# Edge stage of a graph-attention kernel: the steps of a chain of maxima and the work behind it, placed one to a half-pair

## What was changed

The chain's steps, two to a half-pair on TensorE before, are one to a half-pair: carrying rows, the fills and scans, joining, tops and gaps, and the rescaling move by one to three half-pairs. Weightings, one-hot compares, sums and collects come at every second half-pair, those of the last three or four pairs in the following period. The stores (`flush`) and the load of the marks follow.

```diff
--- before.py
+++ after.py
@@ -990,8 +990,8 @@
                 stt(cur[:, j, :], cur[:, j - 1, :] if j else resc[:, :], keep[:, bass.ds(c * PPS + j, 1)], pa[g][:, 0:RW],
                     ALU.mult, ALU.add).then_inc(curred[j], 1)
 
-            COLLECT, COLLECT_LATE = {8: 0, 10: 1, 11: 2, 13: 3}, {0: 4, 1: 5, 3: 6}
-            HOT = {3: 0, 5: 1, 8: 2, 10: 3, 11: 4, 12: 5, 13: 6}
+            COLLECT, COLLECT_LATE = {9: 0, 11: 1, 13: 2}, {1: 3, 3: 4, 5: 5, 7: 6}
+            HOT, HOT_LATE = {5: 0, 8: 1, 10: 2, 12: 3}, {0: 4, 2: 5, 4: 6}
 
             def period(b, par, ahead=True, front=True, back=True, late=True):
 
@@ -1013,11 +1013,15 @@
                         if q == 1:
                             run_forward(c)
                         elif q == 2:
+                            carry_rows(c, was)
+                        elif q == 3:
                             fill(c)
-                        elif q == 3:
+                        elif q == 4:
                             join_rows(c, was)
-                        elif q == 4:
+                        elif q == 5:
                             tops(c)
+                        elif q == 8:
+                            rescale(c)
                         elif q in COLLECT:
                             collect(c, was, COLLECT[q])
                     if front:
@@ -1027,16 +1031,14 @@
                     if back:
                         if q == 0:
                             keep_end(c, was)
-                        elif q == 1:
-                            carry_rows(c, was)
-                        elif q == 2:
+                        elif q == 3:
                             run_back(c)
-                        elif q == 4:
+                        elif q == 5:
                             gaps(c)
-                        elif q == 5:
-                            rescale(c)
                         if q in HOT:
                             node_hot(c, was, HOT[q])
+                    if late and q in HOT_LATE:
+                        node_hot(b - 2, par, HOT_LATE[q])
                 if front:
                     linear_part(b, par)
 
@@ -1110,7 +1112,7 @@
             def period(b, par, ahead=True, back=True, late=True):
 
                 at = values(sp, 0, span(b * PPS + 3, PPS + 4 if ahead else 4))
-                first = (b - 1) * PPS - (4 if late else 0)
+                first = (b - 1) * PPS - (5 if late else 0)
                 for m in range(PPS):
                     if m + 3 < PPS:
                         load_stack(b, par, m + 3, at[m])
@@ -1120,21 +1122,13 @@
                         load_low(b + 1, m, at[m + 4])
                         load_rec(b + 1, m, at[m + 4])
                     if m == 0 and back:
-                        to = values(sp, 2, span(first, 7 if late else 3))
-                    if m == 0 and late:
-                        flush(b - 2, 3, to[0])
-                    elif m == 1 and late:
-                        flush(b - 2, 4, to[1])
-                        flush(b - 2, 5, to[2])
-                    elif m == 2:
+                        to = values(sp, 2, span(first, 7 if late else 2))
+                    if m < 5 and late:
+                        flush(b - 2, m + 2, to[m])
+                    elif m >= 5 and back:
+                        flush(b - 1, m - 5, to[m - 7])
+                    if m == 3:
                         load_marks(b)
-                        if late:
-                            flush(b - 2, 6, to[3])
-                    elif m == 5 and back:
-                        flush(b - 1, 0, to[-3])
-                        flush(b - 1, 1, to[-2])
-                    elif m == 6 and back:
-                        flush(b - 1, 2, to[-1])
 
             sp.wait_ge(setup, marks["ready"])
             for j in range(PPS):
@@ -1151,9 +1145,9 @@
                 period(i * 2 + 2, 0)
                 period(i * 2 + 3, 1)
             period(LAST, 0, ahead=False)
-            to = values(sp, 2, span(LAST * PPS - 4, PPS + 4))
-            for k in range(PPS + 4):
-                flush(LAST - 1 + (k + 3) // PPS, (k + 3) % PPS, to[k])
+            to = values(sp, 2, span(LAST * PPS - 5, PPS + 5))
+            for k in range(PPS + 5):
+                flush(LAST - 1 + (k + 2) // PPS, (k + 2) % PPS, to[k])
             for j in range(PPS):
                 sp.wait_ge(flushed[j], 16 * (NSB + 1))
 
@@ -1232,23 +1226,25 @@
                     pe.wait_ge(assembled, c + 1)
                     nc.tensor.transpose(pc[0:R, turned_at:turned_at + P], lg[:, par, :], ident[:, :])\
                         .then_inc(logits_turned, 1)
+                elif q == 1:
                     pe.wait_ge(run, c + 1)
                     nc.tensor.transpose(pc[0:1, row_at:row_at + R], fwd[:, P - 1:P], ident[0:R, 0:R])\
                         .then_inc(run_turned, 1)
-                elif q == 1:
+                elif q == 2:
                     pe.wait_ge(carried, c + 1)
                     pe.sem_inc(ticks_pe, 1)
                     nc.tensor.transpose(pc[0:R, col_at:col_at + 1], line[:, 0, :], ident[0:1, 0:1])\
                         .then_inc(carry_turned, 1)
+                elif q == 3:
                     pe.wait_ge(back, c + 1)
                     nc.tensor.transpose(pc[0:1, row_at:row_at + R], bwd[:, 0:1], ident[0:R, 0:R])\
                         .then_inc(back_turned, 1)
-                elif q == 2:
+                elif q == 4:
                     pe.wait_ge(joined, c + 1)
                     pe.sem_inc(ticks_pe, 1)
                     nc.tensor.transpose(pc[0:R, col_at + 1:col_at + 2], line[:, 1, :], ident[0:1, 0:1])\
                         .then_inc(join_turned, 1)
-                elif q == 3:
+                elif q == 6:
                     pe.wait_ge(marked, c + 1)
                     pe.wait_ge(hots[0], c + 1)
                     pe.wait_ge(fac_here, c + 1)
@@ -1259,7 +1255,7 @@
                     nc.tensor.transpose(pc[:, back_at:back_at + R], ex[:, :], ident[0:R, 0:R])
                     nc.tensor.transpose(pc[:, top_at:top_at + R], mk[:, :], ident[0:R, 0:R]).then_inc(mark_turned, 1)
 
-            SUMS = {7: 0, 8: 1, 10: 2, 11: 3, 12: 4, 13: 5}
+            SUMS, SUMS_LATE = {8: 0, 10: 1, 12: 2}, {0: 3, 2: 4, 4: 5, 6: 6}
 
             def period(b, par, ahead=True, front_=True, back=True, late=True):
 
@@ -1275,8 +1271,8 @@
                         front(b + 1, 1 - par, f - HPS, windows[PPS - 1])
                     if back:
                         chain(b - 1, 1 - par, q)
-                    if late and q == 1:
-                        gather_sums(b - 2, par, PPS - 1)
+                    if late and q in SUMS_LATE:
+                        gather_sums(b - 2, par, SUMS_LATE[q])
                     if back and q in SUMS:
                         gather_sums(b - 1, 1 - par, SUMS[q])
 
@@ -1319,11 +1315,13 @@
                                                     scale=row[:, at, D + h:D + h + 1])
                 last.then_inc(weighed[j], 1)
 
-            def chain(c, par):
+            def exponentials(c):
                 act.wait_ge(faced, c + 1)
                 nc.scalar.activation(fac[:, 0, 0:H], fac[:, 0, 0:H], ACT.Exp).then_inc(fac_here, 1)
                 act.wait_ge(gapped, c + 1)
                 nc.scalar.activation(ex[:, :], gap[:, :], ACT.Exp, scale=-1.0).then_inc(exped, 1)
+
+            def weights(c, par):
                 half = slice(S * par, S * par + S)
                 act.wait_ge(mark_turned, c + 1)
                 nc.scalar.copy(row[:, half, D:D + H], pc[:, back_at:back_at + R].rearrange("p (s h) -> p s h", h=H))\
@@ -1333,7 +1331,7 @@
                 nc.scalar.activation(scale[:, :], pc[:, fac_at:fac_at + 2 * H], ACT.Copy, bias=1.0)\
                     .then_inc(scale_here, 1)
 
-            WEIGH = {5: 0, 6: 1, 7: 2, 9: 3, 11: 4, 13: 5}
+            WEIGH, WEIGH_LATE = {7: 0, 9: 1, 11: 2, 13: 3}, {1: 4, 3: 5, 5: 6}
 
             def period(b, par, ahead=True, front=True, back=True, late=True):
                 for q in range(HPS):
@@ -1342,10 +1340,12 @@
                         edge_part(b, par, j)
                     elif front and q % 2 == 0 and ahead:
                         edge_part(b + 1, 1 - par, j - PPS)
-                    if late and q == 0:
-                        weigh(b - 2, par, PPS - 1)
-                    if back and q == 4:
-                        chain(b - 1, 1 - par)
+                    if late and q in WEIGH_LATE:
+                        weigh(b - 2, par, WEIGH_LATE[q])
+                    if back and q == 5:
+                        exponentials(b - 1)
+                    if back and q == 6:
+                        weights(b - 1, 1 - par)
                     if back and q in WEIGH:
                         weigh(b - 1, 1 - par, WEIGH[q])
 
```

## The computation

```python
e = x_l[src] + x_r[dst] + (ea @ W_e).reshape(-1, H, C)      # H = 4, C = 64
e = jnp.where(e > 0, e, NEG_SLOPE * e)
logits = jnp.einsum('ehc,hc->eh', e, att)
m = jax.ops.segment_max(logits, dst, num_segments=N)
a = jnp.exp(logits - m[dst])
denom = jax.ops.segment_sum(a, dst, num_segments=N)
out = jax.ops.segment_sum(x_l[src] * (a / denom[dst])[..., None], dst, num_segments=N)
```

## Where the time went without the edit

| what | value |
|---|---|
| time, median of 3 runs | 5141.65 us (5140.8 to 5142.95) |
| profiled execution | 5137.0 us |
| its span | 5135.2 us |
| VectorE busy over the span | 3575.1 us (70%) |
| TensorE busy | 3241.0 us (63%) |
| GpSimd busy | 3139.3 us (61%) |
| ScalarE busy | 2370.8 us (46%) |
| gathers (L1168, GpSimd), 1764 | 1894.2 us busy, 840.1 idle before them, of it 624.6 "issue" |

### Its profile

One profiled execution on the slowest core, in us unless ns is written; L12 is line 12 of the kernel. 1 busy time (PEld: TensorE's weight loads), 2 busy tenths in 40 slices (PEclk: granted clock), 3 DMA queues, 4 the chain that ended last, 5 costly groups with the idle time before them and its releaser, 6 DMA issues. The chain is left out here.

```text
span 5135.2 us, 76083 instructions
## 1 busy us (share of the span) xinstructions
PE 3241.0 (63%) x17666; PEld 2429.6 (47%) x17667; DVE 3575.1 (70%) x8376; ACT 2370.8 (46%) x8938; POOL 3139.3 (61%) x3024
## 2 busy tenths in 40 slices
PE   5662577777777777777777777435564564564520
PEld 2331455555555555555555555224454454453420
DVE  9995899999999999999999999483222222222228
ACT  3431366666666666666666666263211221221200
POOL 0000677777777777777677775265777777777760
PEclk8875799999999999999999999756777787787755
DMA  4434566666666666666666665373111121121155
GB/s 148 148 123 60 152 167 166 161 164 165 165 161 166 161 166 164 165 161 166 162 163 165 163 164 137 81 218 100 34 43 34 38 42 34 38 42 34 38 158 174
DMA packets 568234, 641.31 MB, mean 125 GB/s; under 512 B 170902, under 2 KB 492364, under 8 KB 568013
## 3 DMA queue, kind: packets, MB, share of 16 engines
q1 hardware_dynamic: 406301, 350.18, 25.4%
q0 software_dynamic: 124224, 251.64, 21.4%
q10 hardware_dynamic: 37488, 37.50, 2.2%
HBM read 485.78 MB, written 153.20 MB: 124 GB/s over the span
## 5 line engine op out<-in xcount | busy, mean ns | idle before, releaser
L1168 POOL DMA_INDIRECT gnn_row<-xlx,gnn_rec x1764 | 1894.2, 1074 | 840.1 <-issue 624.6
L1318 ACT ACTIVATE gnn_row<-gnn_row 128x64 f32<-128x64 f32 x7056 | 1727.4, 345 | 0.0
L1989 POOL DMA_INDIRECT gate_tg<-tab,gate_idx x1075 | 1046.7, 974 | 328.9 <-issue 327.3
L1225 PE MATMUL gnn_pa<-gnn_row,gnn_hot 128*128 128x281 f32 x3528 | 1056.6, 446 | 236.4 <-ACT gnn_row L1318 236.3
L1225 PEld LDWEIGHTS gnn_pa<-gnn_row,gnn_hot 128*128 128x128 f32 x3528 | 696.6, 208 | 485.1 <-ACT gnn_row L1318 316.1
L2031 PE MATMUL gate_pU<-xr_ab,gate_w 128*128 x1600 | 418.2, 421 | 615.4 <-ACT gate_hid L2081 593.8
L1211 PE MATMUL gnn_pz<-xr_ab,gnn_hot_t 128*128 x3528 | 720.1, 288 | 0.0
L2031 PEld LDWEIGHTS gate_pU<-xr_ab,gate_w 128*128 128x128 f32 x1600 | 340.5, 215 | 680.7 <-ACT gate_hid L2081 603.5
L886 DVE TENSOR_TENSOR gnn_z<-gnn_pz,gnn_row 128x512 f32<-128x512 f32 x882 | 599.5, 680 | 13.0 <-DMA gnn_row<-xlx,gnn_rec 7.5
L891 DVE SCALAR_TENSOR_TENSOR gnn_z<-gnn_z,gnn_att 128x512 f32<-128x512 f32 x882 | 597.5, 677 | 0.0
L896 DVE TENSOR_REDUCE gnn_lg<-gnn_z 128x8 f32<-128x512 f32 x882 | 593.5, 673 | 0.0
(11 more groups left out here) (387 smaller groups left out, 4098.6 us busy)
## 6 DMA issues: line engine op xcount, KB each, us to landing
acc<-gnn_cur SPq DMA_DIRECT2D x441, 140.5 KB
gnn_low<-g_low SPq DMA_DIRECT2D x441, 128.0 KB, 4.3
gnn_stk<-stack SPq DMA_DIRECT2D x441, 96.0 KB
gnn_row<-xlx,gnn_rec POOLq DMA_INDIRECT x1764
z<-gate_z ACTq DMA_DIRECT2D x100, 256.0 KB, 2.3
mix_z<-z SPq DMA_DIRECT2D x100, 256.0 KB, 7.5
stack<-front_cut SPq DMA_DIRECT2D x25, 768.0 KB, 4.6
gate_tg<-tab,gate_idx POOLq DMA_INDIRECT x1075
```

The costliest lines, as they stand in the source:

```text
L1168: pool.indirect_dma_start(out=row[:, S * par + G * j + t, 0:WL], out_offset=None, in_=xlx_d, in_offset=bass.IndirectOffsetOnAxis(ap=rec[:, ...
L1225: last = nc.tensor.matmul(pa[g][:, 0:RW], hot[:, g, t, :], row[:, S * par + G * j + t, :], start=(t == 0), stop=(t == G - 1))
L1318: last = nc.scalar.activation(row[:, at, cols], row[:, at, cols], ACT.Copy, scale=row[:, at, D + h:D + h + 1])
L1989: pool.indirect_dma_start(out=tg[:, u, w * TW:(w + 1) * TW], out_offset=None, in_=tab_d, in_offset=bass.IndirectOffsetOnAxis(ap=idx[:, u, ...
```

## Forecast, written ahead of the run

VectorE, working 39.3 of each 42.6 us period, was taken as the bound, with GpSimd's gathers next at 40.0. A period of about 40.2 gains 2.35 us x 62 = 146 us, so about 4996 us, range 4955 to 5080.

## Timing with the edit

Run time stayed within half a per cent, up by 0.22%.

| what | before | after |
|---|---|---|
| time, median of 15 runs each | 5141.95 us | 5153.19 us |
| ratio | | 1.0022, 95% interval 1.0014 to 1.003 |
| profiled execution, its span | 5137.0, 5135.2 us | 5154.32, 5152.2 us |

The kernel became slower by 0.2%. The forecast was 4996 us, with a range of 4955 to 5080.

A forecast was written before the change was run, and what follows sets the result against it.

The forecast's parts named there:

- What bounds the stage: Edge stage: VectorE is nearly full, busy 922.8 of 1000 us, working 39.3 us of each 42.6 us period.
- the 3.3 us to be won: VectorE's waiting per period in the edge stage, mostly collects on TensorE's sums; at most 204 us over some 62 periods.
- the 0.5 that was left for them: VectorE's collects: about 0.5 us of waiting stays, as sums of late pairs still stand right behind a chain step.
- The next limit: GpSimd's gathers, busy plus issue: 40.0 us for each superblock, at most 0.7 above VectorE's work.
- The strongest way to lose: TensorE's four sums behind chain steps each come late: 5.4 instead of 3.3 us a period, about 5270 us; slower had 0.08.

## Looking back

### Why the prediction was wrong

**What bounds the stage, and the 3.3 us to be won: right.** The prediction read from the trace before that VectorE works 39.3 of the 42.6 us of a period and waits 3.3, mostly for TensorE's sums. The changed kernel with its score reading one operand from PSUM ran a period of 40.5 us (1000 us x 14 / 346 half-pairs) and took 5020 us, close to the 40.2 and 4996 that were forecast. So the new order does remove most of those waits, and a gain of some 2.3% is there as long as the gathers keep up. That the time came so close is partly luck: two terms of the sum were off in opposite directions. The gathers, forecast as the limit with 40.0 us a period, needed only 28 x (0.994 + 0.304) = 36.3 us in that run, and the collects waited 1.3 us a period instead of the 0.5 that was left for them.

**The next limit: the step that failed.** The prediction took GpSimd's gathers at the price they had before, 1894.2 us busy plus 624.6 of issue over 63 superblocks, 40.0 us each, as if that price did not depend on what VectorE does. In the changed kernel the same 1764 gathers took 2139.8 plus 535.8, which is 42.5 us for each superblock: the period that the kernel had before. GpSimd went from 1.075 us a gather, with waits for TensorE, to 1.216 us and no wait at all, and the add on VectorE began to wait for gathered rows, 50.1 of 1000 us. The forecast price also had waiting in it: in the changed kernel, which has nothing but the fixed 0.304 us ahead of each gather, 1764 gathers have 536 us of issue, not 624.6. Without that waiting the old price is 38.6 us, so the new order raised it by 3.9. That the new limit falls almost exactly on the old period is, as far as the runs show, chance.

**The main cause of the outcome** is that a gather which begins while VectorE is in a score or a one-hot compare, each reading two operands from SBUF, waits until that ends before it does its own 0.95 us. The even spacing put the gathers in step with VectorE: of those that began in a score there were 175 instead of 116, and they took 1.56 us instead of 1.25, 77 of them over 1.55 us, held through a score and the compare behind it; before there was none of these. Three runs show it. With the score's second operand moved to PSUM and the order of VectorE's instructions kept, gathers that begin in a score took 0.96 us and the time fell from 5153 to 5020 us; the same edit to the kernel before, where GpSimd was not alone the limit, left 5134 against 5140. With the operands as they were and the compares moved away from the scores, the gather fell to 1.054 us and the time to 5050 us.

The Trainium skill, "SBUF — State Buffer", section "Who interferes with whom", states that a VectorE instruction with two SBUF inputs contends with a GpSimd instruction that reads SBUF. The trace agrees: 1.56 us with both inputs in SBUF, 0.96 with one of them in PSUM. That rule could have given the prediction its missing rival.

**The strongest way to lose, TensorE's late sums: real, but not what decided.** The prediction feared four stalls of 1.35 us a period. The changed kernel's collects waited 29.3 us in 1000 for the pairs after the first, 1.25 us a period (it had left 0.5). Some late sums are long, as TensorE's windows show, after (length, PE busy, granted clock, DMA):

```profile
2007.60:2009.60 2.00, 2.00 (x9) 1.00 0.72 165
...
2020.46:2023.80 3.34, 3.34 (x9) 0.56 0.77 171
2027.50:2029.50 2.00, 1.95 (x8) 1.00 0.83 160
...
2033.86:2037.40 3.54, 3.54 (x8) 0.55 0.72 194
```

Sums of one pair take about 2.0 us at a clock of 1.00 (the 2.4 GHz level) and 3.3 to 3.5 us at 0.56 and 0.55 (mostly at 1.2 GHz). Both slow ones came behind waits of TensorE for a chain step: 1.20 us idle ahead of the step before the first, and 1.06 us ahead of that before the second; the fast one at 2027.5 came behind such a wait too, 1.31 us, so the wait alone does not settle it. The collects' waiting was undersized by 0.75 us a period, 47 us over 62 periods. In the changed kernel it does not set the period, because GpSimd fills that without a gap. With the gathers freed it is what is left of the waiting: 1.3 us a period (32.9 us in 1000, 24.7 periods).

### What to carry to other kernels

When a change takes the waits out of a nearly full engine, price the next limit at what it will cost in the new order, not at its mean in the old one: here that mean hid two kinds of gathers, 0.95 us alone and up to 2.1 us against certain operations of another engine. Gathers on GpSimd next to VectorE operations with two SBUF operands can fall in step with them; look for two such operations back to back, and move them apart or put one of the operands into PSUM. No gather that began in the add, which reads one operand from PSUM, or in the sums, a reduction of one operand, was held in the kernels before and after.

### What the runs showed of the hardware that was not expected

A score that starts during a gather does not always hold it. In the kernel before, 57 gathers began in the sums (L896, one operand) with a score starting 0.24 to 0.60 us later; all took 0.94 to 0.96 us, and the scores were not held up either (no idle before them, 0.65 to 0.69 us long). Behind a scan it is different: gathers that began in the changed kernel's forward scan or fill, which read one operand from PSUM, took 1.79 to 1.87 us, held to the end of the score that started 0.32 to 0.39 us after them. With the score's operand in PSUM such gathers took 0.95 us, 22 in the forward scan of the changed kernel and 12 in the fill of the kernel before, so these scans do not hold a gather by themselves. Why a score holds it behind a scan and not behind the sums stays open.

Scores and compares are not the only operations that hold a gather. In the kernel before with the score's operand in PSUM, four gathers that began 0.12 to 0.19 us into the tops scan, which reads two operands from SBUF, took 1.04 to 1.11 us. And two SBUF tensors are not needed: in the kernel before, 20 gathers that began 0.05 to 0.12 us into the one-hot expansion (L876, one bf16 tensor and a scalar for each partition) took 1.05 to 1.11 us.
